# Moving the casts of the linear queries' and keys' bfloat16 parts from VectorE to ScalarE

**Profile.** One profiled execution on the slowest core, in us unless ns is written; L12 is line 12 of the kernel. 1 busy time (PEld: TensorE's weight loads), 2 busy tenths in 40 slices (PEclk: granted clock), 3 DMA queues, 4 the chain that ended last, 5 costly groups with the idle time before them and its releaser, 6 DMA issues.

```text
span 1208.5 us, 24536 instructions
## 1 busy us (share of the span) xinstructions
PE 999.8 (83%) x8420; PEld 583.0 (48%) x8488; DVE 822.0 (68%) x1933; ACT 588.2 (49%) x984; POOL 408.9 (34%) x594
## 2 busy tenths in 40 slices
PE   4865799988656999889988899889888899898892
PEld 1542233335532333357774333357774333287892
DVE  6335978765779787755778787753778787046774
ACT  1432065666320656755442556665442556755561
POOL 3330011225310114255531114255531353223771
PEclk8786899999868999999999999999999999989996
DMA  3503231143032000331250000331250010031422
GB/s 111 162 2 90 72 121 62 66 141 102 8 101 65 13 4 18 103 109 27 54 155 15 20 3 16 100 102 36 56 153 18 13 30 16 11 92 59 121 69 83
DMA packets 66142, 78.50 MB, mean 65 GB/s; under 512 B 12694, under 2 KB 47766, under 8 KB 65766
## 3 DMA queue, kind: packets, MB, share of 16 engines
q1 hardware_dynamic: 60134, 64.86, 18.8%
q0 software_dynamic: 5888, 12.07, 4.1%
HBM read 52.12 MB, written 27.92 MB: 66 GB/s over the span
## 4 chain that ended last, share of the span: by engine, by line
PE 47%; DVE 27%; issue 7%; ACT 7%; DVEq 4%; POOL 4%; DMA 3%; SPq 1%; POOLq 0%; ACTq 0%
DVE MXP L1448 9%; PE PS L816 9%; PE PS L799 7%; PE PS L741 6%; PE PS L861 5%; ACT WORK L1053 4%; PE PS L640 3%; PE PS L623 2%; PE PS L660 2%; PE PS L870 2%; PE PS L647 2%; DVE WORK L1709 1%; PE PS L668 1%; PE PS L744 1%; POOL out_rows L1185 1%
## 5 line engine op out<-in xcount | busy, mean ns | idle before, releaser
L1053 ACT ACTIVATE WORK<-PS 128x1024 f32<-128x1024 f32 (+3 forms) x384 | 292.1, 813 | 278.0 <-PE PS L799 277.1
L1448 DVE TENSOR_REDUCE MXP<-PS 128x1 f32<-128x512 f32 (+3 forms) x608 | 360.9, 656 | 57.9 <-PE PS L741 21.8
L1145 POOL TENSOR_SCALAR_AFFINE_SELECT WORK<-WORK 128x256 f32<-128x256 f32 (+1 forms) x384 | 189.2, 501 | 577.7 <-ACT WORK L1053 477.6
L741 PE MATMUL PS<-KS,QS 128*128 128x512 bf16 (+3 forms) x726 | 218.2, 339 | 44.2 <-DVE MXP L1448 30.5
L799 PE MATMUL PS<-QS,KS 128*128 128x512 bf16 (+3 forms) x742 | 174.5, 329 | 15.1 <-ACT WORK L1053 9.9
L816 PE MATMUL PS<-WORK,VS 128*9 128x512 f32 (+3 forms) x1536 | 161.3, 492 | 7.8 <-POOL WORK L1145 6.9
L741 PEld LDWEIGHTS PS<-KS,QS 128*128 128x128 bf16 x768 | 75.3, 99 | 187.5 <-DVE MXP L1448 143.2
L1185 POOL DMA_INDIRECT out_rows<-WORK,SCATTER x92 | 94.8, 1031 | 118.6 <-ACT WORK L1083 107.6
L799 PEld LDWEIGHTS PS<-QS,KS 128*128 128x128 bf16 x768 | 64.9, 98 | 91.5 <-ACT WORK L1053 45.9
L744 PE MATMUL PS<-CSTB 128*128 128x128 bf16 x512 | 102.3, 227 | 3.0 <-DVE MXP L1448 1.9
L1018 ACT COPY WORK<-PS 128x512 f32<-128x512 f32 x128 | 74.3, 589 | 49.1 <-PE PS L623 49.0
(11 more groups left out here) (218 smaller groups left out, 1386.0 us busy)
## 6 DMA issues: line engine op xcount, KB each, us to landing
q_parts<-PARTS SPq DMA_DIRECT2D x48, 128.0 KB, 2.3
QS<-q_parts SPq DMA_DIRECT2D x64, 96.0 KB
KS<-k_parts SPq DMA_DIRECT2D x64, 96.0 KB
QS<-q_parts SPq DMA_DIRECT2D x64, 64.0 KB
KS<-k_parts SPq DMA_DIRECT2D x64, 64.0 KB
k_parts<-PARTS SPq DMA_DIRECT2D x24, 128.0 KB, 2.5
KS<-out_rows SPq DMA_DIRECT2D x6, 512.0 KB, 6.0
XT<-in_x_cols SPq DMA_DIRECT2D x4, 512.0 KB, 3.6
```

The lines of the kernel that those rows point to most:

```text
L741: last = nc.tensor.matmul(PS[:, bank, m * n:(m + 1) * n], QS[:, 2 * g + j // 2, tile(qt)], KS[:, 4 * g + j, k0:k0 + n], start=True, stop=n ...
L1053: nc.scalar.activation(probs[:, at % 2, 2 * pair:2 * pair + 2, 0:n], PS[:, 2 * pair:2 * pair + 2, 0:n], ACT.Exp, scale=SCALE).then_inc(exp ...
L1145: pool.affine_select(out=v, in_=v, compare_op=ALU.is_ge, fill=0.0, base=0, pattern=[[0, heads], [1, P]], channel_multiplier=-1).then_inc(d ...
L1448: nc.vector.tensor_reduce(MXP[:, slot, heads[0]:heads[0] + len(heads), qt], src, AX.X, ALU.max).then_inc(ring_read, 1)
```

**Old kernel.**

| | before |
|---|---|
| median of 3 runs | 1207.28 us (1205.43 to 1209.91) |
| profiled execution's own time | 1210.21 us |
| its span | 1208.5 us |
| TensorE matmul busy | 999.8 us (83%) |
| VectorE busy | 822.0 us (68%) |
| ScalarE busy | 588.2 us (49%) |
| GpSimd busy | 408.9 us (34%) |
| share of the chain that ended last | PE 47%, DVE 27%, ACT 7%, issue 7% |

**Task.**

```python
# B, T, D, H = 4, 1024, 128, 16; heads of 8
qp = elu(x @ Wq.T + bq) + 1          # per head
kp = elu(x @ Wk.T + bk) + 1
v  = x @ Wv.T + bv
# for each token t, with kv and ksum summed over the tokens up to t:
num = einsum('bhd,bhde->bhe', qp, kv)
den = einsum('bhd,bhd->bh', qp, ksum) + 1e-6
x = layernorm(x + (num / den) @ Wo.T + bo)
h = x + softmax_attention(rmsnorm(x, g1))      # causal
y = h + moe(rmsnorm(h, g2))                    # 8 experts, top 2
out = layernorm(x + y)
```

**Patch.** ScalarE makes both casts of each half. VectorE makes the two subtractions, the first (`middle`) in the job in which the whole split was made before, the second (`least`) one job later, at its beginning. Three new semaphores order the hand-overs. In ScalarE's `project` of job r the second cast of half r - 2 comes ahead of the job's exponential and the first cast of half r - 1 behind it. ScalarE runs two jobs more (4 and 5) at the start.

```diff
@@ ScalarE
             def project(b, r):
+                if 2 <= r < 6:
+                    act.wait_ge(linear_rem, b * 4 + r - 1)
+                    nc.scalar.copy(PARTS[:, r % 2, 1, :], SRC[:, r % 2, :]).then_inc(linear2_done, 1)
                 if r < 4:
                     act.wait_ge(proj_full, b * 4 + r + 1)
                     if r >= 2:
                         act.wait_ge(phi_done, b * 4 + r - 1)
                     nc.scalar.activation(TERMS[:, r % 2, :], PS[:, 5 + r % 2, :], ACT.Exp,
                                          bias=COLS[:, r // 2:r // 2 + 1]).then_inc(phi_exp, 1)
+                if 1 <= r < 5:
+                    n = r - 1
+                    act.wait_ge(phi_done, b * 4 + n + 1)
+                    if n >= 2:
+                        act.wait_ge(linear_stored[n % 2], PART_SUM * (2 * b + 1))
+                    elif b:
+                        act.wait_ge(soft_stored[n], PART_SUM * b)
+                    nc.scalar.copy(PARTS[:, n % 2, 0, :],
+                                   PHI_QT[:, half(n)] if n < 2 else SRC[:, n % 2, :]).then_inc(linear1_done, 1)
...
-            for r in range(4):
+            for r in range(6):
                 project(0, r)
@@ VectorE
-            def split(b, which, n):
-
-                src = PHI_QT[:, half(n)] if which == 0 and n < 2 else SRC[:, n % 2, :]
-                parts, rem = PARTS[:, n % 2], SRC[:, n % 2, :]
-
-                if n >= 2:
-                    dve.wait_ge(linear_stored[n % 2], PART_SUM * (2 * b + 1))
-                elif b:
-                    dve.wait_ge(soft_stored[n], PART_SUM * b)
-                nc.vector.tensor_copy(parts[:, 0, :], src)
-                dve.drain()
-                nc.vector.tensor_tensor(rem, src, parts[:, 0, :], ALU.subtract)
-                dve.drain()
-                nc.vector.tensor_copy(parts[:, 1, :], rem)
-                dve.drain()
-                nc.vector.tensor_tensor(parts[:, 2, :], rem, parts[:, 1, :], ALU.subtract)
+            def middle(b, n):
+
+                src = PHI_QT[:, half(n)] if n < 2 else SRC[:, n % 2, :]
+                dve.wait_ge(linear1_done, b * 4 + n + 1)
+                nc.vector.tensor_tensor(SRC[:, n % 2, :], src, PARTS[:, n % 2, 0, :], ALU.subtract)
+                dve.drain().then_inc(linear_rem, 1)
+
+            def least(b, n):
+
+                dve.wait_ge(linear2_done, b * 4 + n + 1)
+                nc.vector.tensor_tensor(PARTS[:, n % 2, 2, :], SRC[:, n % 2, :], PARTS[:, n % 2, 1, :], ALU.subtract)
                 dve.drain().then_inc(parts_ready, 1)
 
             def project(b, r):
                 bank = 5 + r % 2
+                if 2 <= r < 6:
+                    least(b, r - 2)
                 if r < 4:
...
                 if 1 <= r < 5:
-                    split(b, 0, r - 1)
+                    middle(b, r - 1)
```

More of the change, by code:

```diff
@@ L256, in block_program @@
         parts_ready = sem("parts_ready")
+        linear1_done, linear_rem, linear2_done = sem("linear1_done"), sem("linear_rem"), sem("linear2_done")
         linear_stored = [sem("linear_stored_0"), sem("linear_stored_1")]
```

**Outcome.** Over 20 runs each the changed kernel took 1212.14 us (1209.65 to 1213.87) and the kernel before 1208.37 us (1205.43 to 1213.64).

A forecast was written before the change was run, and what follows sets the result against it. In the attention stretch read, the chain of waits ran through VectorE's jobs for some 19 us, with ScalarE's exponentials and TensorE beside it. Sum: 1207.3 + 5.1 (overlapped batches) - 1.5 (start) = 1210.9 us, range 1203 to 1219.

The forecast's parts named there:

- The start: Batch 0's jobs, which run alone: job 5's additions begin at about 27.6 instead of 29.09 us, a gain of 1.5 us.
- ScalarE's idle time: Beside attention: 7.3 us would hold 5.0 us of copies, but lies mostly behind the stretch in which they come.
- the exponentials of step 35: ScalarE's exponentials beside attention that began at 759.17 us: job 2 holds them until about 761.6 us.
- those of step 40: ScalarE's exponentials beside attention that began at 769.64 us: copies of the last part hold them until about 773.7 us.
- Each overlapped batch: Batches 1 to 3, jobs beside the previous batch's last sixteen attention steps: 1.7 us lost each, 5.1 us in all.
- VectorE's length: Beside attention, the length of VectorE's jobs cost TensorE 2.1 us in two waits.
- The way to the other side: ScalarE has room, TensorE's 2.1 us go in three batches, plus 1.5 at the start: about 1199.5 us; faster by over 0.5%: 0.13.

**Why the prediction was right or wrong.**

The main cause of the loss: each stretch in which the changed jobs run beside attention grew from 25.49 to 26.74 us, because ScalarE's casts, and its waits for VectorE's remainder, stand ahead of exponentials that TensorE waits for. Four lengths of that stretch take it apart:

- With VectorE's casts left out and nobody making them it took 23.53 us: the shorter VectorE alone gains 1.96 us, as TensorE no longer waits for its additions.
- With VectorE as before and ScalarE making the same eight copies from data that wait for no other engine it took 25.56 us. There TensorE's matmuls wait for ScalarE and for GpSimd's masking behind it and not once for VectorE, so the 2.03 us from 23.53 to 25.56 are read as the price of the copies' own time. That this price holds beside a shorter VectorE is read from the traces; a kernel with both and no hand-over was not run.
- With the change in place and only the wait of ScalarE's second cast for VectorE's remainder taken away it took 25.66 us, 0.10 more.
- The change itself took 26.74 us, 1.08 more, for that wait.

So the copies' own time uses up the whole gain of the shorter VectorE (-1.96 + 2.03 us), and what makes the change a loss is the hand-over: 1.08 of the 1.25 us are the wait for the remainder.

- The forecast was 1210.9 us, within 0.5% as the likeliest and on the side of slower, by 3.6 us. Measured were 1212.14 us, slower by 3.3 us (2.2 to 4.5). Of the 1.2 us between the two times 1.1 come from the kernel before, which measured 1208.37 us over 20 runs and not the 1207.28 us of the first three.
- The start was forecast to gain 1.5 us, with the additions of job 5 at 27.6 instead of 29.09 us. They began at 27.52 us and the start became 1.48 us shorter. This step was right. The change at the start alone left the total time unresolved (ratio 1.0002, 0.9985 to 1.0018).
- That ScalarE's idle time lies mostly behind the place where the copies come, and would not hold them, was borne out: copies that wait for nobody already held the exponentials of step 35 by 0.82 us and those of step 40 by 2.20 us. They left the total as it was (+0.07 us a stretch) only because TensorE's wait for VectorE went in exchange.
- Each overlapped batch was forecast to lose 1.7 us, as the exponentials of step 35 would be late by 2.4 us and those of step 40 by 4.1, of which TensorE's wait for VectorE would absorb about 2. The mechanism was right: ScalarE stood for VectorE's remainder 0.99 us, twice a stretch, and some 2.2 us were absorbed. The lateness is the term that was sized too large: 1.94 and 3.41 us measured, and so 1.25 us lost. One part of it is that eight copies were counted as 5.0 us, 0.62 each; in the changed kernel ScalarE's next instruction started about 0.52 us after the start of a cast (758.62 and 759.14 us), and its busy time in the stretch grew by 4.1 us.
- VectorE's length was priced at 2.1 us of TensorE's waits a batch. With its casts left out and nobody making them the stretch took 1.96 us less and the kernel 1198.4 us. The price was nearly right.
- The way to the other side, about 1199.5 us, needed the shorter VectorE and copies for which ScalarE has room. There was no such room: 2.03 us of copies stand against 1.96 us of gain.

That 3.6 and 3.3 us lie so near each other is in part luck. The parts that the traces show, three stretches of +1.25 us and a start of -1.5 us, make +2.3 us, and the forecast had the stretches too dear by 1.35 us together. The 1.0 us between the parts and the measured 3.3 is not explained. With the change beside attention alone the ratio was 1.0054 (1.0033 to 1.0075), that is 6.5 us or at least 4.0, where the stretches hold 3.75 us. The mean granted clock was lower there (0.9245 against 0.9296 in the runs of the kernel before beside it), and the spread of those runs would put about 2 us on such a difference; whether the change causes it stays open.

The Trainium skill, page "ScalarE: Activation LUTs", section "Rules for kernel authors", advises VectorE and not ScalarE for simple operations such as additions and maxima, as VectorE is up to about three times as fast per element in bfloat16. Here the operation is a cast from float32, and for 128x512 it took 0.43 us on VectorE and 0.62 us on ScalarE, a factor of 1.4. The advice points the right way, but what the move costs is set by what stands behind the casts: exponentials on ScalarE for which TensorE waits.

**What to carry to other kernels.**

Before work is moved to an engine with idle time, two things are to be priced where the work will stand: its own time ahead of instructions that another engine waits for, and each wait that it brings for the engine it was taken from, since everything queued behind the link waits too. Here the first cost 2.03 us a stretch, read from the traces, and the second 1.08, against a gain of 1.96. A test of the work alone, with the rest as it was, can mislead: it showed +0.07 us, because the copies' delay took the place of the very wait that the full change removes. The test that prices the work directly is the same one beside the shorter VectorE, which was not run here.

The length of a stretch between two marks that both kernels have (here mostly equal to 0.06 us between batches while the granted clock was 1.00) settles such a question when the total, with 4 to 8 us between lowest and highest run, can't.

The Trainium skill, page "Perfetto Trace Analysis", section "Optimization Strategy", tells the reader to find the gaps of the engine in question, the semaphore that each waits for, and the instruction that will raise it. Here that reading gave 2.1 us of TensorE's gaps to VectorE, which the run without VectorE's casts bore out with 1.96 us; the same question put to the new order (whom will ScalarE wait for, and what stands behind it) points to the loss.

**What the runs showed beside it.**

The stretches beside attention repeat closely in the three batches of a kernel where the granted clock was 1.00: 25.49, 25.48 and 25.49 us with the change at the start alone, 26.74, 26.74 and 26.75 in the changed kernel, 23.53, 23.52 and 23.53 without VectorE's casts. The one exception is 25.78 beside 25.49 us in the kernel before: there TensorE waited a second time for VectorE's additions, 0.33 us. In an undisturbed stretch it waits once, for 1.75 us. And yet the stages between them vary by up to 5 us between kernels that have the same instructions there: from the end of the jobs of batch 2 to the begin of those of batch 3 the kernel before took 247.30 us at a mean granted clock of 0.97, the one with the change at the start alone 250.00 us at 0.95, and the one without VectorE's casts 244.88 us at 0.97. Such variation hid a gain of 1.5 us completely.

The buffer of the parts, two slots that are stored to memory before they are filled again, was another surprise. In the changed kernel the store ended ScalarE's idle time before the first cast of a half in 4 places, 1.6 us in all. With the second cast moved behind the first, a single such idle time came to 1.95 us beside attention and to 3.94 and 4.43 us at the start, since all three stores of a half are issued only when its last part is made, which needs the second cast.
